# A graph network of four layers: who weighs the edge rows, and who adds two biases, in the attention sums

**Trace summary.** One profiled execution on the slowest core, in us unless ns is written; L12 is line 12 of the kernel. 1 busy time (PEld: TensorE's weight loads), 2 busy tenths in 40 slices (PEclk: granted clock), 3 DMA queues, 4 the chain that ended last, 5 costly groups with the idle time before them and its releaser, 6 DMA issues. The chain is left out here.

```text
span 8166.7 us, 104388 instructions
## 1 busy us (share of the span) xinstructions
PE 5797.9 (71%) x26988; PEld 4310.8 (53%) x26988; DVE 5054.1 (62%) x12843; ACT 4095.7 (50%) x8982; POOL 4390.0 (54%) x3698
## 2 busy tenths in 40 slices
PE   0894079888999799377679777899676680384087
PEld 0783057666776577255556555776454450252054
DVE  6100368777778311786557778557787983574398
ACT  0352357777777422244556544566443783354233
POOL 0757676666665467255876455136354326203677
PEclk9997589999999888688889888899887885696588
DMA  4674666666666455365767565777565875795586
GB/s 57 204 241 153 201 198 224 221 218 220 223 219 212 160 198 193 123 206 183 261 238 253 180 209 195 267 275 251 166 210 189 318 287 184 256 335 206 204 311 240
DMA packets 751453, 1774.27 MB, mean 217 GB/s; under 512 B 159564, under 2 KB 345170, under 8 KB 750766
## 3 DMA queue, kind: packets, MB, share of 16 engines
q1 hardware_dynamic: 574366, 1505.15, 52.4%
q0 software_dynamic: 126016, 255.86, 11.3%
q10 hardware_dynamic: 50768, 9.83, 1.0%
HBM read 894.27 MB, written 884.01 MB: 218 GB/s over the span
## 5 line engine op out<-in xcount | busy, mean ns | idle before, releaser
L1560 POOL DMA_INDIRECT first_got<-sums,first_xw_in x392 | 404.1, 1031 | 427.1 <-PE first_ps_t L1586 313.4
L1125 DVE SCALAR_TENSOR_TENSOR sum_run<-sum_run,not_first_d,sum_rows 128x256 f32<-128x256 f32 x588 | 359.1, 611 | 351.1 <-ACT sum_rows L1095 321.1
L1632 PE MATMUL first_ps_h<-wa,first_at 128*128 128x264 f32 x1568 | 384.5, 400 | 98.9 <-DVE first_x_in L1745 79.9
L1038 POOL DMA_INDIRECT sum_rows<-h3b,loc x196 | 192.6, 983 | 485.5 <-POOLq L177 426.1
L1621 PE MATMUL first_ps_h<-w,first_zt 128*128 128x256 f32 x1568 | 450.4, 410 | 0.0
L1893 PE MATMUL gat_f_node_h<-w,nodes_t 128*128 128x256 f32 x1536 | 441.6, 410 | 0.0
L1893 PE MATMUL gat_s_node_h<-w,nodes_t 128*128 128x256 f32 x1080 | 393.8, 499 | 0.0
L1632 PEld LDWEIGHTS first_ps_h<-wa,first_at 128*128 128x128 f32 x1568 | 299.1, 196 | 164.1 <-issue 73.8
L1146 PE MATMUL sum_carry<-sum_run,carry_mat_d 128*128 128x256 f32 x6 | 3.0, 602 | 538.2 <-DVEq L1128 538.2
L1644 PE MATMUL first_ps_h<-wb,first_bt 128*128 128x264 f32 x1568 | 368.5, 389 | 6.4 <-ACT first_h2a_out L1705 5.0
L1472 ACT ACTIVATE nodes_o<-nodes_x,nodes_ln_o_nm,nodes_ln_o_rs 128x256 f32<-128x256 f32 x392 | 213.5, 596 | 306.2 <-DVE nodes_ln_o_nm L1465 306.2
(11 more groups left out here) (478 smaller groups left out, 18645.3 us busy)
## 6 DMA issues: line engine op xcount, KB each, us to landing
sums<-sum_run SPq DMA_DIRECT2D x112, 896.0 KB, 4.1
x<-first_x_out SPq DMA_DIRECT2D x196, 512.0 KB, 6.9
first_xw_in<-xw SPq DMA_DIRECT2D x98, 528.0 KB, 4.6
h2a<-first_h2a_out SPq DMA_DIRECT2D x98, 528.0 KB, 7.8
h2b<-first_h2b_out SPq DMA_DIRECT2D x98, 528.0 KB, 5.7
project_x<-in_x SPq DMA_DIRECT2D x98, 512.0 KB
xw<-project_rows SPq DMA_DIRECT2D x98, 512.0 KB, 3.1
first_x_in<-in_x SPq DMA_DIRECT2D x98, 512.0 KB, 5.9
```

The lines of the kernel that those rows point to most:

```text
L1125: st.then(nc.vector.scalar_tensor_tensor(run[:, s, j, :], prev, t["not_first"][:, g * GE + j:g * GE + j + 1], rows[:, u, j, 0:D], ALU.mult ...
L1560: nc.gpsimd.indirect_dma_start(out=got[:, b, j, :], out_offset=None, in_=sums[:, :], in_offset=bass.IndirectOffsetOnAxis(ap=xw_in[:, b, j, ...
L1632: last = nc.tensor.matmul(ps_h[:, j, 0:RW], at[:, s, c, j * P:(j + 1) * P], wa[:, c, :], start=c == 0, stop=c == 1)
```

**Starting point.**

| | before |
|---|---|
| median of 3 executions | 8169.31 us (8165.08 to 8175.1) |
| the profiled execution | 8168.54 us, span 8166.7 us |
| VectorE (DVE) busy | 5054.1 us, 62% |
| GpSimd (POOL) busy | 4390.0 us, 54% |
| TensorE (PE) busy | 5797.9 us, 71% |
| ScalarE (ACT) busy | 4095.7 us, 50% |
| mean granted TensorE clock | 0.853 of full speed |
| first attention sum, 3371 to 3755 us | DVE busy 304.15 us, POOL 204.81, PE 277.17, clock 0.79 |
| second, 4713 to 5131 us | DVE busy 331.99 us, POOL 227.03, PE 327.50, clock 0.83 |
| third, 5885 to 6300 us | DVE busy 326.86 us, POOL 218.66, PE 315.78, clock 0.81 |

**Reference program.**

```python
# GAT with 8 heads (layer 1)
a = ex / denom[dst]
msg = ft[src] * a[:, :, None]
rst = jax.ops.segment_sum(msg, dst, num_segments=N)
...
# GAT with 4 heads (layer 2, twice)
w = e / jnp.clip(denom, 1e-16)[dst]
out = jax.ops.segment_sum(w[:, :, None] * h[src], dst, num_segments=n_nodes)
...
# layer 3
def _block(x, edge_index, edge_weight, g, bln, W, b):
    h = _layer_norm(x, g, bln)
    h = _gcn_conv(h, edge_index, edge_weight, W, b)
    h = jax.nn.relu(h)
    return x + h
x = _block(x, edge_index, edge_weight, ln6_g, ln6_b, W6, b6)
x = _block(x, edge_index, edge_weight, ln7_g, ln7_b, W7, b7)
return x @ Wp.T + bp
```

**Change tried.**

`weigh` is issued by VectorE, ahead of the additions of the group before, and no longer by GpSimd. The last argument of this `Weave` is False, so that VectorE also adds the biases b6 and b7 in the slots of the attention sums; GpSimd keeps bp. Order and semaphores are otherwise the same.

```diff
--- before.py
+++ after.py
@@ -1012,16 +1012,16 @@
                 lead_in, lead_stored = ph.gather_sem("lead_in"), ph.gather_sem("lead_stored")
                 per_group = 16 * GE if index is not None else 16
                 half = EG // 2
-                weave = Weave(ph, nodes, slots, EG + 4, True)
+                weave = Weave(ph, nodes, slots, EG + 4, False)
                 block = ph.block()
 
                 def by_edge(array):
                     return array.rearrange("(p t) c -> p t c", p=P)
 
-                def weigh(pool, g):
+                def weigh(dve, g):
                     u = g % ahead
-                    pool.wait_ge(landed[u], per_group * (g // ahead + 1))
-                    nc.gpsimd.tensor_tensor(
+                    dve.wait_ge(landed[u], per_group * (g // ahead + 1))
+                    nc.vector.tensor_tensor(
                         rows[:, u, :, :].rearrange("p j (h c) -> p j h c", h=heads),
                         rows[:, u, :, :].rearrange("p j (h c) -> p j h c", h=heads),
                         weights_of[:, :, g * GE:(g + 1) * GE].rearrange("p h j -> p j h")[:, :, :, None].broadcast_to([P, GE, heads, D // heads]),
@@ -1042,8 +1042,6 @@
                     for tau in range(weave.taus):
                         if tau < EG and index is not None:
                             gather(tau)
-                        if tau < EG and heads:
-                            weigh(pool, tau)
                         weave.on_pool(pool, tau)
 
                     for s in range(2):
@@ -1131,6 +1129,8 @@
                     for tau in range(weave.taus):
                         if tau < EG and factor_col is not None:
                             factor(tau)
+                        if tau < EG and heads:
+                            weigh(dve, tau)
                         if 0 <= tau - 1 < EG:
                             add_up(tau - 1)
                         weave.on_vector(dve, tau)
```

**Effect.** New time over old: 0.9831, so faster.

| | before | after |
|---|---|---|
| median | 8169.21 us | 8026.85 us (8016.75 to 8046.19, 4 executions) |
| ratio | | 0.9831, 95% interval 0.9819 to 0.9843 |
| the profiled execution | 8168.54 us, span 8166.7 us | 8046.19 us, span 8044.4 us |
| VectorE busy | 5054.1 us | 5052.0 us, 63% |
| GpSimd busy | 4390.0 us | 3830.5 us, 48% |

The kernel is 142 us faster (1.7%). VectorE took over 84 products and 200 bias additions, and yet the sum of its busy time did not change: 5054.1 us before, 5052.0 us after. Its old busy time contained waiting, as the experiments show.

What follows compares the result with a forecast made beforehand. VectorE was taken to set the pace in the three attention sums. Some 76 us from 84 turns and 40 us from 27 slots without additions, taken as 120 us in all, gave 8050 us, between 7990 and 8125.

Steps and rivals of the forecast that it cites:

- VectorE sets the pace in the three attention sums: In three stages of 384 to 418 us each, VectorE was said to be busy for about 80%.
- the 1.26 us wait for a bias: In a one-slot turn, VectorE's only idle time of size, for GpSimd's bias L1873, was to vanish: 1.26 us.
- 1 us of the residual addition: In a one-slot turn, L1993 was to lose about 1.02 us, from 1.74 down to 0.72 us.
- 2.2 us inside the seven additions: In a one-slot turn, additions L1125, stretched while GpSimd works, were to lose about 2.2 us.
- VectorE's product would take 2.15 us of a turn: The weighing over 1792 elements, moved to VectorE, was estimated at 2.15 us from 1.225 us for 1024.
- 0.9 us was forecast: Net gain of a one-slot turn: 4.5 us lost against 3.6 us of work that VectorE takes on.
- the 84 turns with additions gain 76 us: Over the three attention sums, a net 0.9 us in each of 84 turns, some 76 us.
- the 27 slots without additions gain 1.5 us each, 40 in all: Slots without additions in the three stages each lose waits and stretching of about 1.5 us, 40 us more.
- TensorE and ScalarE would keep up: By their busy times both engines keep slack, so most of the 120 us should reach the end.
- The way to the other side: Product of say 4 us, or slots waiting on VectorE's longer chain: 1.5 to 2 us a turn, 8205 us; slower 0.07.

**Why the prediction was right, and where its terms were off.**

The forecast was 8050 us between 7990 and 8125; measured were 8026.85 us, 142 us below the kernel before where 120 were forecast. The mechanism was right; two terms of the sum were off in opposite directions, and the total hid part of that.

The main cause is a standstill of VectorE that the profile books as busy time. An instruction of VectorE with two tensors in SBUF stood still until the GpSimd product or sum beside it, which also reads SBUF, had ended. The kernel with the change plus one GpSimd product per group on a tile that nobody uses took 8256 us, 229 us more, and beside 63 of the 84 products a residual addition of VectorE's stretched from 0.69 us to 3.6 or 3.7; with GpSimd filling that tile for 3.24 us a group instead, the addition took 0.69 us and the kernel 8039 us. The Trainium skill, page "SBUF — State Buffer", section "SBUF: two separate sides", says that a VectorE instruction with two SBUF inputs and a GpSimd instruction that reads SBUF exclude each other for the whole of an instruction. The trace agrees: the product on the unused tile ended at 4921.13 us, and the addition that it held up since 4918.06 ended at 4921.68.

Point by point:

- That VectorE sets the pace in the three attention sums: right. A turn with one slot on VectorE fell from 13.20 to 12.04 us, and the three stages together from 1324.1 to 1186.7 us. That is 137.4 us, beside 142 by the medians of whole executions.
- That a turn loses the 1.26 us wait for a bias, 1 us of the residual addition and 2.2 us inside the seven additions: right, the last partly by luck. The turn read for it had 5.35 us for seven additions, against 3.4 as the most that they should take alone, which gives 1.95 and not 2.2; most turns had 5.85, and alone the seven take 3.60. Nor does the residual addition end with GpSimd's bias, but 0.55 us behind it (4876.93 against 4876.38 us in the turn read). In a typical turn the stretch from the first of the additions to the instruction behind them went from 6.10 to 3.84 us. With the weighing alone moved it was 4.73 us, so GpSimd's weighing had cost 1.35 us of it and its bias b6 0.9. The stretch from the statistics ahead of the second residual addition (L1993) to the instruction behind it went from 3.17 to 1.61 us, although VectorE's own bias b7 had come in between.
- That VectorE's product would take 2.15 us of a turn: too much. It takes 1.99 us and moves the next instruction by 1.91. With 0.73 us for bias b6 the sum of a turn is -2.26 - 1.56 + 1.91 + 0.73 = -1.18 us, between typical turns of 13.20 and 12.04 us; 0.9 us was forecast. Over the 23 one-slot turns of the second stage it was 25.2 us, 1.10 each.
- That the 84 turns with additions gain 76 us: too little, and the larger miss. The 69 one-slot turns of the three stages gained 37.6, 25.2 and 25.3 us, and at 1.2 us for each of the 15 others the 84 come to about 106 us (an estimate). The first stage gave more than the two others because of its opening, which was not foreseen: before, GpSimd weighed four groups in a row for 13.43 us there and VectorE's first seven additions stood at 12.37 us; after, they take 3.60.
- That the 27 slots without additions gain 1.5 us each, 40 in all (with the 76 that makes 116, rounded to 120): too much. The twelve turns with two slots gained 11.3, 12.0 and 8.4 us, and behind the last additions the stages gained 8.4, 10.3 and 0.9 us; 1.8 us were lost ahead of the first. Less 1.2 us for each of the 15 turns among them, that leaves about 31 us (an estimate). In the second stage it was more than forecast, 1.9 us for a second slot and 2.1 behind the last additions; in the third almost nothing was left behind the last additions, since no slot there adds a residual any more.
- That TensorE and ScalarE would keep up: right for the one-slot turn shown, where VectorE is idle for 0.24 us behind its additions and nowhere else for as long; in a few others it waits about 1 us for TensorE's product (0.90 and 1.00 us in two of the second stage). In a two-slot turn VectorE now waits 1.89 us for ScalarE's copy of a product before bias b6.
- The way to the other side, a product of 4 us or a longer chain through VectorE: neither came.

That both parts moved together mattered. With the biases alone on VectorE the kernel took 8101 us, 75 us less than before and not more, because the weighing, left on GpSimd, held VectorE up (seven additions took 6.05 us). With the weighing alone it took 8204 us (28 us more), because VectorE did 1.91 us of work to be rid of a standstill of 1.35 us a turn while its waits for GpSimd's biases stayed. The sum of the two is 47 us; together they gave 142. With the biases gone from GpSimd, the weighing left there costs the additions 2.2 to 2.45 us in about half of the turns, and in others 2.9 us on a residual addition, which takes 3.62 us where it takes 0.69 undisturbed. That is more than the 1.91 us for which VectorE does the weighing itself: moving it as well took the three stages from 1246.6 to 1186.7 us.

**What to carry to other kernels.**

Before counting an offload to GpSimd as free, compare the durations of VectorE's two-input instructions within a group. For the additions the mean was 782 ns and the median 485. The residual addition L1993 was held up nearly every time in these stages (1.74 us), so there the median shows nothing, and its shortest time, 0.69 us, is the measure. In the turns shown the long ones ended about 0.55 us behind a GpSimd instruction. Where VectorE sets the pace, an elementwise product that takes it 1.99 us can be worth taking back from GpSimd, but only together with whatever else it would wait for there; try the parts in all combinations. If something must stay on GpSimd beside a busy VectorE, a fill, which only writes, cost nothing here (8039 us against 8027, the same within the intervals), and a product or sum should fall on instructions of VectorE that are not held up: here the statistics kept 0.75 us for two and the sum from PSUM 0.68 us beside GpSimd's product.

**What the runs showed of the hardware.**

- Beside GpSimd's product, VectorE's statistics (one input, 0.42 us each) and the sum L1998 (one input in PSUM, 0.68 us) kept their times in all three stages of every run; only instructions with two SBUF inputs stretched.
- In the turns read, the order is that of arrival. A residual addition that waits behind GpSimd's bias bp (the addition on L1885) gets its turn before GpSimd's next product, and that product is then held up itself: 3.69 us in nearly all turns of the second and third stage before the change, 3.24 us where no VectorE instruction was waiting (about half of the groups with the biases alone on VectorE).
- The same work by both engines: a bias over 512 elements 1.26 us on GpSimd and 0.69 on VectorE, the weighing over 1792 elements 3.24 and 1.99 us. The Trainium skill, page "GPSIMD Engine Reference", section "Engine selection", calls GpSimd about two times slower for elementwise work with two inputs. These runs have 1.8 and 1.6 times.
